# A place of its own for piece 0 of each weight slab, and another order of the update of f at the end of a pass

## The chip, the cores and the metric

The kernel runs on one core of a Trainium2 chip. The metric is the device time of one execution in microseconds (us); of several runs the median counts. TensorE (PE) multiplies matrices, VectorE (DVE) turns tiles and updates, ScalarE (ACT) copies and squares, SyncE (SP) issues the weight loads, and sixteen DMA engines carry them.

## What is computed

The input is group-normalised and convolved; the result, padded, is `flat_y`. Then five passes of gradient descent run against one large matrix `W_exp` of 8192 x 10368 fp32 numbers (340 MB), which is far too large to stay on the chip:

```python
def step(fy, _):
    r = flat_x - fy @ W_exp.T
    e = jnp.sqrt(jnp.sum(r * r))
    grad = -(r / e) @ W_exp
    return (fy - LR * grad, e)
flat_y, energies = jax.lax.scan(step, flat_y, None, length=NUM_ITERS)
opt = flat_y.reshape(B, C_OUT, HP, HP)[:, :, P:-P, P:-P]
return opt + _conv(x, Wbyp, 0)
```

`flat_y` has 32 rows (the batch) of 10368 numbers. `NUM_ITERS` is 5, so the matrix has to be read five times. The outer function adds `x` to this.

## The kernel before

**Tiling.** A pass reads the rows of `W_exp` in 43 steps: first a head of 128 rows, then 42 slabs of 192 rows. The 10368 columns are cut into four quarters that lie on four groups of 32 partitions, so a slab is 128 partitions wide and six tiles (`XS = 6`; four in the head) deep. It is loaded as six pieces: four of 512 columns (pieces 0 to 3, of `w_pieces` or `head_pieces`, 1536 KB each in a slab and 1024 KB in the head), one of 288 (piece 4, `w_left`) and one of 256 (piece 5, `w_right`).

**One step.** For each slab, DVE turns the pieces chunk by chunk into `wT` (function `turn`, line 384; ten chunks, two for each of pieces 0 to 3, one for each of pieces 4 and 5). PE multiplies the turned chunks with `fT` (`product1`, line 522), which gives `y`; ACT copies `y`, PE folds it (line 533), DVE turns the fold into `sT` (line 405). In the following step PE multiplies `sT` with the slab as it was loaded and adds it to the gradient that stays in PSUM: `product2` (line 545) for pieces 0 to 3, which ends with the semaphore `main_done`, and `product2_last` (line 557) for pieces 4 and 5, which ends with `last_done`. So a slab is needed until the middle of the step after its own.

**Buffers and loads.** There are two buffers, `slab[0]` and `slab[1]`, each as large as a slab, and the steps take them in turn. SP issues the loads of a step (`load_step`, line 218) when the step before last has freed the buffer: it waits for `main_done`, issues pieces 0 to 3 (`split=4`), waits for `last_done`, issues pieces 4 and 5. For slab 2 of a pass the split is 2, as the head's smaller pieces lie closer together than those of a slab.

**The end of a pass** (`pass_end`, on DVE line 413 and on PE line 581). After the last slab's products the gradient lies in six PSUM banks in another order than `fT`. DVE turns the four main banks into `gT` (line 429) and the last two into `gT_last` (line 433); PE moves both back through `fold` (lines 595 and 603); DVE then updates `fT` piece by piece (`step_f`, line 445), each with a wait on `g_moved`. In between DVE turns the chunks 0 to 9 of the next pass's head (`turn_after`), and PE starts the head's `product1` for a piece as soon as its update is done (`f_ready`). PE and DVE run their instructions strictly in the order in which they are written; nothing reorders them. `gT` and `gT_last` use the columns of `wT` that belong to chunks 8 and 9, so these two chunks can be turned only after the moves.

The code of the loop over the slabs stands once; the steps around the end of a pass are written out for every pass.

Of the kernel before, what the change touches and what calls it, by code (L numbers as in the profile page):

```python
# [11 lines left out]
PASSES, LR = 5, 0.01  # L12
# [7 lines left out]
QUADS = 4  # L20
# [40 lines left out]
def build(nc, x_in, wff_in, wbyp_in, w_pieces, w_left, w_right, head_pieces, head_left, head_right, out):  # L61
# [4 lines left out]
    with ExitStack() as ctx:  # L66
# [7 lines left out]
        slab = [slabs[:, i * XS * QUARTER:(i + 1) * XS * QUARTER] for i in range(BUFS)]  # L74
# [18 lines left out]
        room, at = slab[1], 0  # L93

        def carve(cols):
            nonlocal at
            at += cols
            assert at <= XS * QUARTER
            return room[:, at - cols:at]
# [20 lines left out]
        end_room = slab[1]  # L120
# [69 lines left out]
        def piece_of(b, n, xs=XS):  # L190

            return slab[b][:, xs * STARTS[n]:xs * (STARTS[n] + WIDTHS[n])]
# [4 lines left out]
        @block.sync  # L197
        def _(sp):
            def load_piece(s, b, n):
                source = w_pieces[s, n] if n < 4 else (w_left, w_right)[n - 4][s]  # L200
                nc.sync.dma_start(piece_of(b, n), source).then_inc(landed[b][n], 16)  # L201

            def load_head(b, n):
                source = head_pieces[0, n] if n < 4 else (head_left, head_right)[n - 4][0]
                nc.sync.dma_start(piece_of(b, n, HEAD_XS), source).then_inc(landed[b][n], 16)
# [3 lines left out]
            for n in range(PIECES):  # L209
                load_head(0, n)  # L210
# [4 lines left out]
            for n in range(PIECES):  # L215
                load_piece(0, 1, n)

            def load_step(S, load, split=4):

                sp.wait_ge(main_done, S - 1)  # L220
                for n in range(split):
                    load(n)
                sp.wait_ge(last_done, S - 1)
                for n in range(split, PIECES):
                    load(n)

            def load_slab(m, S, b, split=4):
                load_step(S, lambda n: load_piece(m - 1, b, n), split)

            for p in range(PASSES):  # L230
                first, b = p * STEPS, p % 2
                if p > 0:
                    load_step(first, lambda n: load_head(b, n))
                    load_slab(1, first + 1, 1 - b)

                load_slab(2, first + 2, b, split=2)
                load_slab(3, first + 3, 1 - b)
                with sp.Fori(0, SLABS // 2 - 2) as i:
                    for j in range(2):
                        load_slab(i * 2 + (4 + j), i * 2 + (first + 4 + j), (b + j) % 2)  # L240
                load_slab(SLABS, first + SLABS, b)
# [100 lines left out]
        def _(dve):  # L342
# [30 lines left out]
            def turn(S, n, b, loads, xs=XS, free=False):  # L373
# [9 lines left out]
                of = piece_of(b, piece, xs).rearrange("p (x i a) -> p x i a", x=xs, a=Q)[:, :, at:at + blocks]  # L383
                nc.vector.transpose(to, of).then_inc(t_ready, 1)  # L384

            for n in range(EARLY):
                turn(0, n, 0, 1, HEAD_XS, free=True)
# [19 lines left out]
            def step(S, b, loads, xs_last=XS):  # L407
                turn(S, 0, b, loads)
                turn_s(S - 1, 1 - b, xs_last)
                for n in range(1, CHUNKS):  # L410
                    turn(S, n, b, loads)

            def pass_end(p):
# [3 lines left out]
                def turn_after(*chunks):  # L417
                    if not final:
                        for n in chunks:
                            turn(after, n, 1 - b, after // 2 + 1, HEAD_XS)  # L420
# [5 lines left out]
                turn_after(2, 3, 4)  # L426
# [33 lines left out]
            for n in range(EARLY, CHUNKS):  # L460
                turn(0, n, 0, 1, HEAD_XS, free=True)
            for p in range(PASSES):
                first = p * STEPS
                step(first + 1, 1 - p % 2, (first + 1) // 2 + 1, HEAD_XS)
                with dve.Fori(0, SLABS // 2 - 1) as i:
                    for j in range(2):
                        step(i * 2 + (first + 2 + j), (p + j) % 2, i + ((first + 2 + j) // 2 + 1))
                step(first + SLABS, p % 2, (first + SLABS) // 2 + 1)
                pass_end(p)
# [10 lines left out]
        def _(pe):  # L480
# [56 lines left out]
            def product2(b, xs=XS, first=False, final=False):  # L537


                for x in range(xs):  # L540
                    for n in range(4):
                        for q in range(QUADS):
                            rows = slice(q * Q, (q + 1) * Q)
                            at = (2 * x + q % 2) * B
                            last = nc.tensor.matmul(g_bank[q][n * B:(n + 1) * B, :], sT[rows, at:at + B],  # L545
                                                    piece_of(b, n, xs)[rows, x * BANK:(x + 1) * BANK],
                                                    start=first and x == 0, stop=final and x == xs - 1)
                last.then_inc(main_done, 1)

            def product2_last(b, xs=XS, first=False, final=False):  # L550

                for x in range(xs):
                    for h in range(2):
                        for pair in range(2):
# [4 lines left out]
                                                    piece_of(b, 4 + h, xs)[rows, at:at + HALVES[h]],  # L559
# [3 lines left out]
            def step(S, b, loads_of_next, xs_last=XS, xs_next=XS, first=False):  # L563
# [3 lines left out]
                product2(1 - b, xs_last, first)  # L567
                product2_last(1 - b, xs_last, first)
# [12 lines left out]
            def pass_end(p):  # L581
# [3 lines left out]
                product2(b, final=True)  # L585
                pe.wait_ge(e_sum, p + 1)
                nc.tensor.matmul(e_sum_at[b], quarter_ones[:, :], e_col[:, 0:1], start=True, stop=True).then_inc(e_total, 1)
                product2_last(b, final=True)
# [24 lines left out]
            for p in range(PASSES):  # L613
                first = p * STEPS
                first_step(p)
                step(first + 1, 1 - p % 2, (first + 2) // 2 + 1, HEAD_XS, first=True)
                with pe.Fori(0, SLABS // 2 - 1) as i:
                    for j in range(2):
                        if j == 0:
                            step(i * 2 + (first + 2), p % 2, i + ((first + 3) // 2 + 1))  # L620
                        else:
                            step(i * 2 + (first + 3), 1 - p % 2, i + ((first + 4) // 2 + 1))
                step(first + SLABS, p % 2, (first + STEPS) // 2 + 1, XS, HEAD_XS if p < PASSES - 1 else 0)
                pass_end(p)

# [36 lines left out]
```

## Time and profile before

| what | us |
|---|---|
| median of 3 runs | 4182.23 (4179.77 to 4184.98) |
| the profiled execution, its own time | 4180.52 |
| its span, first to last instruction | 4178.7 |
| PE busy (matmul) | 3956.2 (95%) |
| DVE busy | 3816.6 (91%) |
| ACT busy | 207.7 (5%) |
| DMA share over most of the span | 0.9 or more in nearly every slice |

Three engines are nearly full at once: PE, DVE and the DMA engines. A mean over the span doesn't tell which of them sets the time; it has to be read for one stretch at a time, and there the question is which wait ends last. The span is divided by four ends of passes into five similar parts, and in the page's forty slices the moved bytes fall below 400 GB/s at the start, at the four ends of passes and at the end of the program. The granted clock of TensorE was 0.997 of its full 2.4 GHz.

### The profile page before, as it was taken

To read this page: it belongs to the slowest core of one execution; us is meant where nothing else is said; L and a number is where in the kernel's file an instruction comes from. 1 tells how busy PE (TensorE), PEld (TensorE's weight loads), DVE (VectorE), ACT (ScalarE), POOL (GpSimd) and SP (SyncE) were. 2 spreads that over 40 slices of the span, in tenths; PEclk is the share of its full clock that TensorE was granted. 3 is DMA by queue.
4 is the path that set the end of the run, shared out by engine and by line. 5 is a ranking of instruction groups with operands and counts; after the bars stand their busy time and mean duration, and the time that the engine had idled before them with its cause. 6 is when DMAs were issued, how large, how long until landed. Compare 5 with 4: busy or idle time off the path is not lost.

```text
span 4178.7 us, 189148 instructions
## 1 busy us (share of the span) xinstructions
PE 3956.2 (95%) x87698; PEld 2530.2 (61%) x87698; DVE 3816.6 (91%) x2473; ACT 207.7 (5%) x656; POOL 6.5 (0%) x13
## 2 busy tenths in 40 slices
PE   4999999999999999999999999999999999999998
PEld 2666666656666666566666665666666656666665
DVE  5999999989999999899999998999999889999997
ACT  0000000000000000000000000000000000000000
POOL 0000000000000000000000000000000000000000
PEclk9999999999999999999999999999999999999999
DMA  8999999999999999999999999999999999999997
GB/s 276 420 422 423 423 423 422 423 382 420 423 423 423 423 423 423 379 422 423 423 423 423 422 422 375 422 424 422 423 422 423 399 389 422 423 422 423 422 423 298
DMA packets 204538, 1717.56 MB, mean 411 GB/s; under 512 B 24896, under 2 KB 37920, under 8 KB 93984
## 3 DMA queue, kind: packets, MB, share of 16 engines
q1 hardware_dynamic: 186672, 1701.92, 97.6%
q10 hardware_dynamic: 17776, 14.25, 1.4%
q8 instruction: 80, 1.31, 0.1%
q14 instruction: 10, 0.08, 0.0%
HBM read 1711.60 MB, written 4.47 MB: 411 GB/s over the span
## 4 chain that ended last, share of the span: by engine, by line
PE 44%; DMA 41%; DVE 10%; issue 3%; SPq 0%; DVEq 0%; ACT 0%; ACTq 0%; POOL 0%; POOLq 0%
DMA slab<-w_pieces 41%; PE bank L545 33%; DVE wT L384 10%; PE bank L522 9%; PE bank L557 2%; PE bank L533 1%; SPq L201 0%; DVE fT L445 0%; DVEq L380 0%; DVE wT L429 0%; ACT y_sb L323 0%; ACTq L310 0%; DMA slab<-f_scratch 0%; PE bank L495 0%; DVE sT L405 0%
## 5 line engine op out<-in xcount | busy, mean ns | idle before, releaser
L384 DVE STREAM_TRANSPOSE wT<-slab 128x1536 f32<-128x1536 f32 (+2 forms) x2150 | 3671.5, 1755 | 251.6 <-DMA slab<-w_pieces 246.4
L522 PE MATMUL bank<-wT,fT 128*32 128x192 f32 (+1 forms) x34830 | 1618.9, 327 | 122.8 <-DVE wT L384 100.1
L522 PEld LDWEIGHTS bank<-wT,fT 128*32 128x32 f32 x34830 | 1124.9, 110 | 611.9 <-DVE wT L384 228.9
L545 PE MATMUL bank<-slab,sT 32*32 32x512 f32 x40960 | 1420.6, 597 | 13.2 <-issue 9.7
L545 PEld LDWEIGHTS bank<-slab,sT 32*32 32x32 f32 x40960 | 756.1, 103 | 547.9 <-issue 280.2
L557 PE MATMUL bank<-slab,sT 64*64 64x256 f32 (+1 forms) x10240 | 670.0, 394 | 1.4 <-issue 1.2
L557 PEld LDWEIGHTS bank<-slab,sT 64*64 64x64 f32 x10240 | 460.0, 133 | 278.3 <-issue 180.0
L323 ACT ACTIVATE y_sb<-bank 128x192 f32<-128x192 f32 (+1 forms) x215 | 70.9, 330 | 3478.5 <-PE bank L522 3478.5
L533 PE MATMUL bank<-y_sb,fold_to 128*128 128x192 f32 (+1 forms) x860 | 196.3, 351 | 26.4 <-ACT y_sb L323 1.0
L533 PEld LDWEIGHTS bank<-y_sb,fold_to 128*128 128x128 f32 x860 | 133.3, 189 | 106.4 <-ACT y_sb L323 106.3
L405 DVE STREAM_TRANSPOSE sT<-bank 128x384 f32<-128x384 f32 (+1 forms) x215 | 117.6, 547 | 44.5 <-PE bank L533 44.2
L326 ACT ACTIVATE squares<-sT 128x384 f32<-128x384 f32 (+1 forms) x215 | 112.0, 521 | 384.2 <-DVE sT L405 384.2
L509 PE MATMUL bank<-x_rows,minus_fold 128*32 128x192 f32 (+1 forms) x430 | 104.7, 325 | 1.7 <-DVE bank L397 1.4
L509 PEld LDWEIGHTS bank<-x_rows,minus_fold 128*32 128x32 f32 x430 | 47.2, 110 | 24.8 <-issue 2.9
L495 PE MATMUL bank<-slab,y_sb 128*32 128x512 f32 x96 | 13.0, 709 | 42.4 <-POOL slab L269 42.4
L326 ACT ACTIVATION_READ_ACCUMULATOR squares<-sT (+1 forms) x215 | 40.1, 187 | 0.0
L495 PEld LDWEIGHTS bank<-slab,y_sb 128*32 128x32 f32 x96 | 3.7, 127 | 50.8 <-issue 50.8
L392 DVE TENSOR_TENSOR slab<-bank,slab 128x512 f32<-128x512 f32 x4 | 2.8, 692 | 26.9 <-PE bank L502 26.8
L429 DVE STREAM_TRANSPOSE wT<-bank 128x512 f32<-128x512 f32 x20 | 12.5, 685 | 14.3 <-PE bank L545 14.3
L445 DVE SCALAR_TENSOR_TENSOR fT<-bank,e_col,fT 128x512 f32<-128x512 f32 (+2 forms) x30 | 18.3, 647 | 0.4 <-PE bank L595 0.2
L399 DVE STREAM_TRANSPOSE fT<-slab 128x2592 f32<-128x2592 f32 x1 | 2.9, 2879 | 8.1 <-DMA slab<-f_scratch 8.1
L371 DVE MEMSET slab<- 32x9216 f32 x1 | 7.7, 7738 | 2.0 <-issue 2.0
(45 smaller groups left out, 49.5 us busy)
## 6 DMA issues: line engine op xcount, KB each, us to landing
slab<-w_pieces SPq DMA_DIRECT2D x840, 1536.0 KB, 12.7
slab<-w_left SPq DMA_DIRECT2D x210, 864.0 KB, 19.5
slab<-w_right SPq DMA_DIRECT2D x210, 768.0 KB, 20.9
slab<-head_pieces SPq DMA_DIRECT2D x20, 1024.0 KB, 10.4
x_rows<-xn_scratch ACTq DMA_DIRECT2D x210, 24.0 KB, 5.4
slab<-xn_scratch ACTq DMA_DIRECT2D x3, 1024.0 KB, 12.5
slab<-head_left SPq DMA_DIRECT2D x5, 576.0 KB, 13.5
slab<-head_right SPq DMA_DIRECT2D x5, 512.0 KB, 14.3
```

Source lines behind the costliest of these rows:

```text
L323: nc.scalar.activation(y_sb[:, 0:xs * Q], y_bank[b][:, 0:xs * Q], ACT.Copy).then_inc(y_copied, 1)
L326: nc.scalar.activation(squares[:, 0:xs * 2 * B], sT[:, 0:xs * 2 * B], ACT.Square, accum_out=energy[:, bass.ds(m, 1)]).then_inc(squared, 1)
L384: nc.vector.transpose(to, of).then_inc(t_ready, 1)
L405: nc.vector.transpose(sT[:, 0:cols], y_bank[b][:, 0:cols]).then_inc(s_ready, 1)
L429: nc.vector.transpose(gT[:, q * BANK:(q + 1) * BANK], g_bank[q][:, :]).then_inc(g_turned, 1)
L445: nc.vector.scalar_tensor_tensor(here, g_bank[n][:, 0:cols], e_col[:, 3:4], here, ALU.mult, ALU.add).then_inc(f_ready, 1)
L495: last = nc.tensor.matmul(banks[r][k * C:(k + 1) * C, :], wff[:, kh, :], x_shift[:, b0:b0 + CONV_IMAGES, kh * H:kh * H + HW], start=(kh == ...
L509: nc.tensor.matmul(y_bank[b][0:B, 0:xs * Q], minus_fold[:, :], x_rows[:, b, 0:xs * Q], start=True, stop=False)
L522: done = nc.tensor.matmul(y[k * B:(k + 1) * B], fT[:, block * B:(block + 1) * B], turned[:, i * rows:(i + 1) * rows], start=(0 < block < Q ...
L533: last = nc.tensor.matmul(to[:, half], fold_to[:, half].rearrange("p q b -> p (q b)"), y_sb[:, 0:xs * Q], start=True, stop=True)
L545: last = nc.tensor.matmul(g_bank[q][n * B:(n + 1) * B, :], sT[rows, at:at + B], piece_of(b, n, xs)[rows, x * BANK:(x + 1) * BANK], start=f ...
L557: last = nc.tensor.matmul(g_bank[4 + pair][2 * h * B:2 * (h + 1) * B, 0:HALVES[h]], sT[rows, 2 * x * B:2 * (x + 1) * B], piece_of(b, 4 + h ...
```

## The change

It has two halves.

The first gives piece 0 of the slabs two places of its own: `first_piece[0]` for even slabs and `first_piece[1]` for odd ones, behind two buffers `rest[0]` and `rest[1]` that hold pieces 1 to 5. The sum of the sizes is what it was. In a run of slabs nothing changes by it. At the end of a pass the head, and only the head, lies in `rest` alone (its pieces 0 to 3 and 5 in the room of a slab's pieces 1 to 3, its piece 4 in that of piece 4). So piece 0 of slab 1 needs no buffer of the last slab any more, and SP issues it right behind the head; piece 0 of slab 2 goes right behind slab 1. SP now waits for `main_done` and `last_done` both ahead of the head's first piece.

The second half reorders the end of a pass. On DVE the chunks 5 and 6 of the head are turned ahead of the gradient's turns, the turns of the last two banks come behind the first two updates, and an update of a main piece waits for the move of that piece alone (`g_moved` counts five steps for each pass in place of two). On PE the sixteen moves of the main pieces run piece by piece, and the moves of the last pieces (`move_last`) stand behind the first four chunks of the head's `product1`.

```diff
         slabs = sb("slab", [P, BUFS * XS * QUARTER])
-        slab = [slabs[:, i * XS * QUARTER:(i + 1) * XS * QUARTER] for i in range(BUFS)]
+        REST = XS * (QUARTER - BANK)
+        FIRST = XS * BANK
+        rest = [slabs[:, i * REST:(i + 1) * REST] for i in range(BUFS)]
+        first_piece = [slabs[:, BUFS * REST + i * FIRST:BUFS * REST + (i + 1) * FIRST] for i in range(BUFS)]
...
-        def piece_of(b, n, xs=XS):
-
-            return slab[b][:, xs * STARTS[n]:xs * (STARTS[n] + WIDTHS[n])]
+        def piece_of(p, b, n, xs=XS):
+
+            if xs == HEAD_XS:
+
+                at = XS * (STARTS[4] - BANK) if n == 4 else xs * (STARTS[4] if n == 5 else STARTS[n])
+                assert n == 4 or at + xs * WIDTHS[n] <= XS * (STARTS[4] - BANK)
+                return rest[b][:, at:at + xs * WIDTHS[n]]
+            if n == 0:
+                return first_piece[(b - p) % 2]
+            return rest[b][:, XS * (STARTS[n] - BANK):XS * (STARTS[n] + WIDTHS[n] - BANK)]
...
                 if p > 0:
-                    load_step(first, lambda n: load_head(b, n))
-                    load_slab(1, first + 1, 1 - b)
-
-                load_slab(2, first + 2, b, split=2)
-                load_slab(3, first + 3, 1 - b)
+
+                    sp.wait_ge(main_done, first - 1)
+                    sp.wait_ge(last_done, first - 1)
+                    load_head(p, b)
+                    load_piece(1, p, 1 - b, 0)
+
+                    sp.wait_ge(main_done, first)
+                for n in range(1, 4):
+                    load_piece(1, p, 1 - b, n)
+                if p > 0:
+                    sp.wait_ge(last_done, first)
+                for n in range(4, PIECES):
+                    load_piece(1, p, 1 - b, n)
+                load_piece(2, p, b, 0)
+
+                sp.wait_ge(main_done, first + 1)
+                for n in range(1, 3):
+                    load_piece(2, p, b, n)
+                sp.wait_ge(last_done, first + 1)
+                for n in range(3, PIECES):
+                    load_piece(2, p, b, n)
+                load_slab(3, first + 3, p, 1 - b)
...
-                turn_after(2, 3, 4)
+                turn_after(2, 3, 4, 5, 6)
                 dve.wait_ge(main_done, last + 1)
                 for q in range(QUADS):
                     nc.vector.transpose(gT[:, q * BANK:(q + 1) * BANK], g_bank[q][:, :]).then_inc(g_turned, 1)
-                turn_after(5)
-                dve.wait_ge(last_done, last + 1)
-                for h in range(2):
-                    nc.vector.transpose(gT_last[:, h * HALVES[0]:(h + 1) * HALVES[0]],
-                                        g_bank[4 + h][:, 0:HALVES[0]]).then_inc(g_turned, 1)
...
-                    dve.wait_ge(g_moved, p * 2 + (2 if n >= 4 else 1))
+                    dve.wait_ge(g_moved, p * 5 + (5 if n >= 4 else n + 1))
...
                 step_f(0)
                 step_f(1)
-                turn_after(6)
+                dve.wait_ge(last_done, last + 1)
+                for h in range(2):
+                    nc.vector.transpose(gT_last[:, h * HALVES[0]:(h + 1) * HALVES[0]],
+                                        g_bank[4 + h][:, 0:HALVES[0]]).then_inc(g_turned, 1)
                 step_f(2)
-                turn_after(7)
                 step_f(3)
 
+                turn_after(7, 8)
                 step_f(4)
-                turn_after(8)
                 step_f(5)
                 turn_after(9)
...
                 for n in range(CHUNKS):
+                    if n == 4 and p > 0:
+                        move_last(p - 1)
                     pe.wait_ge(f_ready, p * 6 + (PIECE_OF[n] + 1))
                     product1(S, n, b, HEAD_XS)
...
-                for q in range(QUADS):
-                    for n in range(4):
+                for n in range(4):
+                    for q in range(QUADS):
                         done = nc.tensor.matmul(g_bank[n][q * Q:(q + 1) * Q, :], fold[n * Q:(n + 1) * Q, :],
                                                 gT[n * Q:(n + 1) * Q, q * BANK:(q + 1) * BANK], start=True, stop=True)
-                done.then_inc(g_moved, 1)
+                    done.then_inc(g_moved, 1)
...
```

How DVE's instructions stand at the end of a pass before, from the turn of the last slab's `sT` on (128x4x8x32 is a turned chunk of the head, 128x512 and 128x288 from a bank are the turns of the gradient, SCALAR_TENSOR_TENSOR is an update of `fT`):

```order
L405 STREAM_TRANSPOSE sT<-bank 128x384
L384 STREAM_TRANSPOSE wT<-slab 128x4x8x32 x2
L425 TENSOR_REDUCE e_col<-energy 128x1
L384 STREAM_TRANSPOSE wT<-slab 128x4x8x32 x3
L429 STREAM_TRANSPOSE wT<-bank 128x512 x4
L384 STREAM_TRANSPOSE wT<-slab 128x4x8x32
L433 STREAM_TRANSPOSE wT<-bank 128x288 x2
L436 RECIPROCAL e_col<-e_col 128x1
L438 TENSOR_SCALAR e_col<-e_col 128x1
L445 SCALAR_TENSOR_TENSOR fT<-bank,e_col,fT 128x512 x2
L384 STREAM_TRANSPOSE wT<-slab 128x4x8x32
L445 SCALAR_TENSOR_TENSOR fT<-bank,e_col,fT 128x512
```

The same stretch of DVE in the changed kernel:

```order
L431 STREAM_TRANSPOSE sT<-bank 128x384
L410 STREAM_TRANSPOSE wT<-slab 128x4x8x32 x2
L451 TENSOR_REDUCE e_col<-energy 128x1
L410 STREAM_TRANSPOSE wT<-slab 128x4x8x32 x5
L455 STREAM_TRANSPOSE wT<-bank 128x512 x4
L457 RECIPROCAL e_col<-e_col 128x1
L459 TENSOR_SCALAR e_col<-e_col 128x1
L466 SCALAR_TENSOR_TENSOR fT<-bank,e_col,fT 128x512 x2
L473 STREAM_TRANSPOSE wT<-bank 128x288 x2
L466 SCALAR_TENSOR_TENSOR fT<-bank,e_col,fT 128x512 x2
L410 STREAM_TRANSPOSE wT<-slab 128x4x8x32
L410 STREAM_TRANSPOSE wT<-slab 128x4x9x32
```

Two turned chunks moved from behind the gradient's turns to ahead of them, and the two turns of 288 columns moved behind the first two updates.

On PE, the same place before, from the moves of the main pieces (512 columns) and of the last pieces (288 and 256) to the head's `product1`:

```order
L595 MATMUL bank<-wT,fold 32x512 x16
L603 MATMUL bank<-wT,fold 32x288 x2
L603 MATMUL bank<-wT,fold 32x256 x2
L603 MATMUL bank<-wT,fold 32x288 x2
L603 MATMUL bank<-wT,fold 32x256 x2
L522 MATMUL bank<-wT,fT 32x128 x81
```

And on PE now:

```order
L620 MATMUL bank<-wT,fold 32x512 x16
L545 MATMUL bank<-wT,fT 32x128 x32
L630 MATMUL bank<-wT,fold 32x288 x2
L630 MATMUL bank<-wT,fold 32x256 x2
L630 MATMUL bank<-wT,fold 32x288 x2
L630 MATMUL bank<-wT,fold 32x256 x2
L545 MATMUL bank<-wT,fT 32x128 x49
```

The eight moves of the last pieces now stand behind 32 of the 81 matmuls of the head's `product1`.

## Rows read from the trace of the kernel before

**Rows 1.** Table of stretches: start and end, length, engines' busy time, clock, DMA share, GB/s

```profile
813.40:832.30 18.90, 18.25 (x416) 11.75 (x412) 17.59 (x12) 0.95 (x3) 0.00 (x0) 1.00 1.01 422
880.00:888.00 8.00, 8.00 (x177) 4.76 (x160) 6.47 (x8) 0.17 (x1) 0.00 (x0) 1.00 0.41 138
925.00:930.00 5.00, 4.42 (x68) 2.47 (x61) 5.00 (x4) 0.00 (x0) 0.00 (x0) 1.00 0.65 209
```

**Rows 2.** Timeline of SP's issues around the first pass's end: start, length, what

```profile
865.59 2.31 SPq L205 DMA_DIRECT2D slab<-head_pieces  x4
868.69 0.33 SPq L205 DMA_DIRECT2D slab<-head_left  x1
...
884.83 1.90 SPq L201 DMA_DIRECT2D slab<-w_pieces  x4
```

**Rows 3.** Timeline of DVE there, merged; in brackets idle time before, and releaser

```profile
877.50 2.33 DVE L384 STREAM_TRANSPOSE wT<-slab 128x1024 f32<-128x1024 f32 x2
...
884.84 2.51 DVE L429 STREAM_TRANSPOSE wT<-bank 128x512 f32<-128x512 f32 x4 [1.53 <-PE bank L545]
887.27 1.20 DVE L384 STREAM_TRANSPOSE wT<-slab 128x1024 f32<-128x1024 f32 x1
888.40 0.80 DVE L433 STREAM_TRANSPOSE wT<-bank 128x288 f32<-128x288 f32 x2
889.13 0.12 DVE L436 RECIPROCAL e_col<-e_col 128x1 f32<-128x1 f32 x1
...
889.51 1.41 DVE L445 SCALAR_TENSOR_TENSOR fT<-bank,e_col,fT 128x512 f32<-128x512 f32 x2
890.83 1.24 DVE L384 STREAM_TRANSPOSE wT<-slab 128x1024 f32<-128x1024 f32 x1
891.99 0.71 DVE L445 SCALAR_TENSOR_TENSOR fT<-bank,e_col,fT 128x512 f32<-128x512 f32 x1
892.62 1.23 DVE L384 STREAM_TRANSPOSE wT<-slab 128x1024 f32<-128x1024 f32 x1
893.78 1.14 DVE L445 SCALAR_TENSOR_TENSOR fT<-bank,e_col,fT 128x512 f32<-128x512 f32 x2
894.83 1.37 DVE L384 STREAM_TRANSPOSE wT<-slab 128x1152 f32<-128x1152 f32 x1
...
896.48 2.89 DVE L384 STREAM_TRANSPOSE wT<-slab 128x1024 f32<-128x1024 f32 x2
...
900.01 16.87 DVE L384 STREAM_TRANSPOSE wT<-slab 128x1536 f32<-128x1536 f32 x10
```

**Rows 4.** Timeline of PE there, merged

```profile
885.04 3.13 PE L557 MATMUL bank<-slab,sT 64*64 64x288 f32 x48
888.10 1.17 PE L595 MATMUL bank<-wT,fold 32*32 32x512 f32 x32
...
906.74 1.67 PE L557 MATMUL bank<-slab,sT 64*64 64x288 f32 x24 [1.06 <-issue]
...
915.28 0.86 PE L522 MATMUL bank<-wT,fT 128*32 128x192 f32 x16 [0.50 <-DVE wT L384]
```

**Rows 5.** The same DVE place at the ends of passes 2 and 3

```profile
1701.29 1.31 DVE L429 STREAM_TRANSPOSE wT<-bank 128x512 f32<-128x512 f32 x2 [1.72 <-PE bank L545]
2520.39 0.72 DVE L429 STREAM_TRANSPOSE wT<-bank 128x512 f32<-128x512 f32 x1 [2.75 <-PE bank L545]
```

**Rows 6.** View of line 595: count, duration in ns (least, median, most)

```profile
L595 PE MATMUL bank<-wT,fold x160: 587/598/612, 888.1 to 4162.8; 32*32 32x512 f32 x160
```

**Rows 7.** Timeline of PE and DVE at the end of the last pass

```profile
4162.17 1.17 PE L595 MATMUL bank<-wT,fold 32*32 32x512 f32 x32
4163.57 3.54 DVE L445 SCALAR_TENSOR_TENSOR fT<-bank,e_col,fT 128x512 f32<-128x512 f32 x6 [0.17 <-PE bank L595]
```

**Rows 8.** Page: DMA queue of code (packets, MB); issues (KB each, us to landing)

```profile
q8 instruction: 80, 1.31, 0.1%
...
slab<-head_pieces SPq DMA_DIRECT2D x20, 1024.0 KB, 10.4
```

More of the change, by code:

```diff
@@ L90, in build @@
         gn_sd = sb("gn_sd", [P, 3, XTILES])
-        room, at = slab[1], 0
+        room, at = slabs[:, REST:], 0
         def carve(cols):
@@ L97, in carve @@
             at += cols
[L98 removed]
+            assert at <= REST + 2 * FIRST
             return room[:, at - cols:at]
@@ L117, in build @@
         gT_last = room[:, QUADS * BANK:QUADS * BANK + 2 * HALVES[0]]
-        end_room = slab[1]
+        end_room = rest[1]
         f_rows = end_room[:, 0:QUARTER]
@@ L214, in _, with load_slab @@
             sp.wait_ge(res_stored, 16 * QUADS)
-            for n in range(PIECES):
-                load_piece(0, 1, n)
-            def load_step(S, load, split=4):
+            load_piece(1, 0, 1, 0)
+            def load_slab(m, S, p, b):
                 sp.wait_ge(main_done, S - 1)
-                for n in range(split):
-                    load(n)
+                for n in range(4):
+                    load_piece(m, p, b, n)
                 sp.wait_ge(last_done, S - 1)
[L224 to L228, printed above, removed]
+                for n in range(4, PIECES):
+                    load_piece(m, p, b, n)
             for p in range(PASSES):
@@ L371, in _, with turn @@
             nc.vector.memset(x_shift[K * C:P], 0.0).then_inc(rows_zeroed, 1)
-            def turn(S, n, b, loads, xs=XS, free=False):
+            def turn(p, S, n, b, loads, xs=XS, free=False):
                 piece = PIECE_OF[n]
@@ L382, in turn @@
                 to = chunk_of_wT(n, xs).rearrange("p (i x d) -> p x i d", x=xs, d=Q)
-                of = piece_of(b, piece, xs).rearrange("p (x i a) -> p x i a", x=xs, a=Q)[:, :, at:at + blocks]
+                of = piece_of(p, b, piece, xs).rearrange("p (x i a) -> p x i a", x=xs, a=Q)[:, :, at:at + blocks]
                 nc.vector.transpose(to, of).then_inc(t_ready, 1)
             for n in range(EARLY):
-                turn(0, n, 0, 1, HEAD_XS, free=True)
+                turn(0, 0, n, 0, 1, HEAD_XS, free=True)
             dve.wait_ge(x_images_in, 16 * QUADS)
@@ L405, in turn_s, with step @@
                 nc.vector.transpose(sT[:, 0:cols], y_bank[b][:, 0:cols]).then_inc(s_ready, 1)
-            def step(S, b, loads, xs_last=XS):
-                turn(S, 0, b, loads)
+            def step(p, S, b, loads, xs_last=XS):
+                turn(p, S, 0, b, loads)
                 turn_s(S - 1, 1 - b, xs_last)
                 for n in range(1, CHUNKS):
-                    turn(S, n, b, loads)
+                    turn(p, S, n, b, loads)
             def pass_end(p):
@@ L419, in turn_after @@
                         for n in chunks:
-                            turn(after, n, 1 - b, after // 2 + 1, HEAD_XS)
+                            turn(p + 1, after, n, 1 - b, after // 2 + 1, HEAD_XS)
                 turn_s(last, b)
@@ L460, in _ @@
             for n in range(EARLY, CHUNKS):
-                turn(0, n, 0, 1, HEAD_XS, free=True)
+                turn(0, 0, n, 0, 1, HEAD_XS, free=True)
             for p in range(PASSES):
                 first = p * STEPS
-                step(first + 1, 1 - p % 2, (first + 1) // 2 + 1, HEAD_XS)
+                step(p, first + 1, 1 - p % 2, (first + 1) // 2 + 1, HEAD_XS)
                 with dve.Fori(0, SLABS // 2 - 1) as i:
                     for j in range(2):
-                        step(i * 2 + (first + 2 + j), (p + j) % 2, i + ((first + 2 + j) // 2 + 1))
-                step(first + SLABS, p % 2, (first + SLABS) // 2 + 1)
+                        step(p, i * 2 + (first + 2 + j), (p + j) % 2, i + ((first + 2 + j) // 2 + 1))
+                step(p, first + SLABS, p % 2, (first + SLABS) // 2 + 1)
                 pass_end(p)
@@ L558, in product2_last, with step @@
                                                     sT[rows, 2 * x * B:2 * (x + 1) * B],
-                                                    piece_of(b, 4 + h, xs)[rows, at:at + HALVES[h]],
+                                                    piece_of(p, b, 4 + h, xs)[rows, at:at + HALVES[h]],
                                                     start=first and x == 0, stop=final and x == xs - 1)
                 last.then_inc(last_done, 1)
-            def step(S, b, loads_of_next, xs_last=XS, xs_next=XS, first=False):
+            def step(p, S, b, loads_of_next, xs_last=XS, xs_next=XS, first=False):
                 fold_y(S - 1, 1 - b, xs_last)
                 product1(S, 0, b, with_s=True)
-                product2(1 - b, xs_last, first)
-                product2_last(1 - b, xs_last, first)
+                product2(p, 1 - b, xs_last, first)
+                product2_last(p, 1 - b, xs_last, first)
                 for n in range(1, CHUNKS):
@@ L615, in _ @@
                 first_step(p)
-                step(first + 1, 1 - p % 2, (first + 2) // 2 + 1, HEAD_XS, first=True)
+                step(p, first + 1, 1 - p % 2, (first + 2) // 2 + 1, HEAD_XS, first=True)
                 with pe.Fori(0, SLABS // 2 - 1) as i:
```

40 lines of the change are left out of this document (22 added, 18 removed).

## The prediction, as it was put on record

> **What bounds the kernel now.** I read the table of stretches first, then the timelines of SP, DVE and PE around the end of the first pass. In the middle of a pass the DMA engines set the time: the stretch 813.40 to 832.30 moves 422 GB/s at a DMA share of 1.01, so the loads have no gap there [rows 1]. At the end of a pass they do have gaps. Between 880 and 888 only 138 GB/s are moved, which loses 8.00 x (1 - 138/422) = 5.4 us; between 925 and 930 it is 209 GB/s, which loses 5.00 x (1 - 209/422) = 2.5 us [rows 1]. The first gap lies around 884.83, when SP may issue slab 1 at last, since the last slab has just left its buffer [rows 2]. The question is what the loads wait for. In the first gap DVE waits for PE (1.53 us ahead of its gradient turns at 884.84, "<-PE"), not for data, and from there to the ten turns that begin at 900.01 and take 16.87 us without a break no DVE row names a DMA as its releaser [rows 3]. PE in turn waits for DVE at the end of that step (0.50 us at 915.28, "<-DVE wT") [rows 4]. So from 884.84 to about 917 the chain runs through DVE, with its data at hand. The buffer for slab 3 comes free at the end of this chain, and that is the second gap. From there on the loads run without a break again. So **what counts is when DVE gets through its list after 884.84**; every us saved there brings the issue of slab 3 forward by a us, and with it the rest of the DMA-bound pass.
>
> **The early piece 0.** It is 1536 KB, that is 1.573 MB / 422 GB/s = 3.73 us of loads [rows 1]. They move from behind 884.83 into the first gap, which shrinks from 5.4 us to about 1.7. But no turn between 884.84 and 917 waits for data [rows 3], and slab 3 is still issued only when PE has finished slab 1. The loads run dry earlier there, and the second gap grows from 2.5 to about 6.2 us. I take **0** for this half; its bounds are 0 and a gain of 3.73 us at each of four ends. In the first pass the piece of slab 2 comes early too; that stands within the same bound, and I take 0 again.
>
> The head pays for it: its first piece now waits for `last_done` as well and is issued at about 868.69 instead of 865.59, 3.10 us later [rows 2]. The cover is the queue of the last slab, which is still being moved then. The head is 5.31 MB (four pieces of 1024 KB [rows 8], one of 576 and one of 512), or 12.6 us at 422 GB/s. The gap around 884 holds 5.4 empty us between 880 and 888, so the head's bytes ended at about 881 to 882.6; they began near 869 to 870, when the later issue comes too. What would be exposed without that cover is bounded by 3.1 us; I take 0. The split of slab 2's loads (pieces 1 and 2, then 3 to 5) changes no wait on this chain.
>
> **The end of a pass on DVE, step by step.** I set t = 0 at 884.84, where the main sums are ready. Before, the last head chunk begins at 896.48 [rows 3] and lasts what a chunk of this size takes from start to start, 891.99 - 890.83 = 1.16 us. It ends at t = 12.80.
>
> After the change:
> - Chunks 5 and 6 come first: 2 x 1.16 = 2.32 us. DVE was idle for 1.53 us there, so they overrun by 0.79. The four gradient turns take 887.27 - 884.84 = 2.43 us and end at t = 3.22 [rows 3].
> - PE's moves cannot start before `product2_last` is through, at 888.10 or t = 3.26 [rows 4], so the overrun costs nothing. At the ends of passes 2 and 3 DVE idles 1.72 and 2.75 us [rows 5], which covers more of it, and the moves start no sooner for that.
> - The update of piece 0 needs the first four of the sixteen moves. One move's record lasts 0.598 us [rows 6] and the sixteen take 1.17 [rows 4], so the starts spread over 0.57 us; the fourth lies about 0.11 behind the first and ends at 3.26 + 0.11 + 0.60 = 3.97. In the last pass, where DVE does wait for these moves, it starts 0.23 us behind their end: 4163.57 - (4162.17 + 1.17) [rows 7]. So the first update starts at t = 4.20; meanwhile the reciprocal and the scale (889.51 - 889.13 = 0.38) are hidden.
> - From there the rest stands back to back, with the starts of before as durations [rows 3]: two updates 1.32, the turns of the last banks 0.73, three updates 0.63 + 1.05, chunk 7 1.16, chunk 8 and the last update 1.65, chunk 9 1.16. Sum 7.70; end at t = 11.90.
>
> So DVE is 12.80 - 11.90 = **0.90 us** earlier at each end. The bounds: if the first move counted only with all sixteen (1.17 us and 0.23 behind it, t = 4.66) it is 0.44; if the early turns were saved whole, 2.32. I take 0.90, as it is built from the rows that stand nearest. The moves of the last pieces now stand behind four chunks of the head on PE; they need `gT_last` (t = 6.25) and are wanted by the update of piece 4 at t = 9.9, so they are covered by 3 us; without that cover they would cost their own half of 1.17 us.
>
> At the four ends this is 4 x 0.90 = 3.6 us. The last pass has no head behind it. There the updates start earlier by 4163.57 - (4162.17 + 0.71 + 0.23) = 0.46, and the turns of the last banks, 0.73, which stood in PE's shadow, now stand between them: 0.2 to 0.3 us lost. Total **-3.4 us**: 4180.52 becomes 4177.1 for the profiled execution, and the median of the runs, 4182.23, becomes **4178.8**. The two lie 1.7 us apart, so half of what I forecast is within the spread of the runs.
>
> **Rivals.**
>
> *The loads were the bound after all.* If some turn of slabs 1 or 2 does depend on the landing, the first gap is worth 3.73 us at each end, 14.9 in all, on top of the rest: 4163.9. For it speaks that DMA is the full engine in mid-pass; against it that no DVE row from 884.84 to 917 has a DMA as its releaser [rows 3]. The Trainium skill, "Perfetto Trace Analysis", section "Identifying Performance Opportunities", says to look for gaps on the most contended engine and that a gap which repeats can mean that there isn't enough SBUF for the next tile. By that rule this change, which finds room for one piece more, would take the 14.9 us. The trace agrees that the gap repeats and not that it is the bound. Chance 0.08.
>
> *Code for PE comes late through busy rings.* The steps at the end of a pass are written out, so their instructions have to be brought in: 80 packets, 1.31 MB, on a queue of their own [rows 8], through the same DMA engines. At 906.74, with the rings full again, PE restarted after 1.06 us in which it waited for nothing but "issue" [rows 4]; inside the gap around 884 there is no such row. Filling the gap may bring such a stop to `product2_last` or the moves, ahead of the first update. One for each end takes 1.06 - 0.90 = 0.2 us more than the reorder gives, 4183 in all; two or three cost up to 3 x 1.06 - 0.90 = 2.3 each, 4191.4. It decides from 0.9 us of stop per end. The Trainium skill, "Runtime: NRT & Kernel Launch", section "Instruction fetch mechanics", calls the crossing of a block of code mostly hidden; by it this rival would be worth 0, and the 1.06 us do not agree. Chance 0.20, of which 0.05 above 4190.6.
>
> *The head comes late.* SP's new wait holds the head back by 3.10 us [rows 2]. A head piece lands 10.4 us behind its issue in the median [rows 8], most of it behind other loads. If that wait does not shrink, the first piece lands at 868.69 + 10.4 = 879.1, and DVE wants it at 877.50 [rows 3]: 1.6 us, up to 3.1, at each of four ends. From 4178.8 + 6.4 to 4178.8 + 12.4, so 4185 to 4191. It decides at a landing after 877.50. Against it: the pieces ahead of it in the queue are the same. Chance 0.07, of which 0.03 above 4190.6.
>
> *It does nothing*: PE, not DVE, sets the pace from 884 to 926, the 0.90 us are waited off, and the time stays at 4182. Chance 0.15.
>
> **How the numbers follow.** The forecast, a gain from the reorder alone, has 0.50; its time is the predicted one. About 0.06 of it (nearly 2.32 us saved at each end), and the 0.08 of the first rival, lie beyond 8.4 us, which is 0.2% and about what a measurement of this kernel can tell from no change (below 4173.9). So faster 0.14, slower 0.05 + 0.03 = 0.08, and 0.78 between. For the range I leave out the first rival and the upper parts of the two slow ones: 4171 (the reorder with 2.32 saved at each end, 9.3 us, and two more of spread) to 4188.
>
> **What would show it.** Right: in the profile after, the first update starts about 4.2 us behind the gradient's first turn would have stood ready, and the last head chunk ends near 11.9; the first gap of the loads shrinks to 2 us and the one before slab 3 grows to about 6. Wrong: a second gap that does not grow while the first one shrinks; PE rows with "issue" inside `product2_last` or the moves; a head turn with a DMA as its releaser; PE no longer waiting for DVE at the end of slab 1's step, which would mean that the bound had passed to PE.

## The result and the profile after

| | before | after |
|---|---|---|
| median (us) | 4180.87 (12 runs, 4177.76 to 4184.98) | 4172.67 (12 runs, 4169.84 to 4177.12) |
| ratio | 1 | 0.9982, interval 0.9974 to 0.9990 |
| profiled execution, its span | 4180.52, 4178.7 | 4175.3, 4173.2 |

The change saves 8.2 us. That is just under the 8.4 us which the prediction took for what can be told from no change, yet the interval of the ratio lies clear of 1. Run again on another chip it saved 4.5 us (experiment 8). The forecast was a gain of 3.4 us, with a range of 4171 to 4188 that holds the measured time. The question is whether the 8.2 us come from where the 3.4 were expected. Ratios, and the medians of the kernels under test, are of executions in the fast state alone; the profiled one of experiment 7 took 7662.93 us, so its trace can't be read beside the others.

Of the page, the span and the row of moved bytes in the forty slices, then the code queue and the landing of the head's pieces:

```profile
span 4173.2 us, 189152 instructions
...
GB/s 279 416 423 423 422 423 423 423 389 420 423 423 422 423 423 422 378 421 423 422 423 422 423 416 391 422 424 422 424 422 423 410 394 422 423 422 423 422 423 292
...
q8 instruction: 80, 1.31, 0.1%
...
slab<-head_pieces SPq DMA_DIRECT2D x20, 1024.0 KB, 9.8
```

Most slices between the ends of passes stay at 420 to 424 GB/s, and the code queue carries the same 80 packets as before [rows 8]. The head's pieces land 9.8 us behind their issue, 0.6 less than before.

The table of stretches of the kernel after, around the ends of passes 1 and 2 (start and end, length, busy us of PE, PEld, DVE, ACT, POOL, granted clock, DMA share, GB/s):

```profile
813.40:832.30 18.90, 18.28 (x416) 11.78 (x410) 17.60 (x12) 0.95 (x3) 0.00 (x0) 1.00 1.01 422
865.00:870.00 5.00, 5.00 (x104) 3.74 (x100) 4.74 (x4) 0.00 (x0) 0.00 (x0) 1.00 0.78 285
880.00:888.00 8.00, 7.36 (x174) 4.21 (x143) 6.75 (x10) 0.17 (x1) 0.00 (x0) 1.00 1.03 422
919.00:927.00 8.00, 7.87 (x196) 4.57 (x168) 8.00 (x6) 0.00 (x0) 0.00 (x0) 1.00 0.49 167
...
1738.00:1748.00 10.00, 10.00 (x251) 6.72 (x238) 10.00 (x7) 0.00 (x0) 0.00 (x0) 1.00 0.60 220
1758.00:1768.00 10.00, 9.26 (x202) 5.53 (x174) 10.00 (x7) 0.00 (x0) 0.00 (x0) 1.00 0.95 365
```

The gap around 884 is closed (422 where [rows 1] have 138), and the one before slab 3 has grown to 8.00 x (1 - 167/422) = 4.8 us, from 2.5. A new, small one stands at 865 to 870 (285 GB/s; 400 before), where the head now waits. At the end of pass 2 the same two stretches read, in the kernel before:

```profile
1738.00:1748.00 10.00, 9.98 (x234) 6.65 (x216) 10.00 (x7) 0.00 (x0) 0.00 (x0) 1.00 0.98 387
1758.00:1768.00 10.00, 8.60 (x194) 5.09 (x172) 10.00 (x7) 0.00 (x0) 0.00 (x0) 1.00 0.74 278
```

There the loads stopped late (1758 to 1768) and PE with them (8.60 of 10 us). After the change they stop ahead of that (1738 to 1748), while PE works through. The timeline of PE shows what happened to it. End of pass 2, from slab 1's `product2_last` to slab 2's `product2`, before:

```profile
1745.08 3.92 PE L522 MATMUL bank<-wT,fT 128*32 128x192 f32 x89
1749.96 2.60 PE L522 MATMUL bank<-wT,fT 128*32 128x192 f32 x57 [0.96 <-issue]
...
1755.02 6.42 PE L545 MATMUL bank<-slab,sT 32*32 32x512 f32 x174
1762.84 1.10 PE L545 MATMUL bank<-slab,sT 32*32 32x512 f32 x18 [1.40 <-issue]
```

The same stretch after:

```profile
1745.58 6.36 PE L545 MATMUL bank<-wT,fT 128*32 128x192 f32 x146
...
1754.40 6.42 PE L568 MATMUL bank<-slab,sT 32*32 32x512 f32 x174
1761.57 1.10 PE L568 MATMUL bank<-slab,sT 32*32 32x512 f32 x18 [0.74 <-issue]
```

Before, PE stops twice with nothing to wait for but "issue", 2.36 us in all; after, once, for 0.74. No load explains this: in that stretch DVE waits only for PE (2.56 us at 1753.94 before, 1.00 us at 1753.32 after). What the stops do follow is the code. The trace has every packet of the code queue, each one block of 16 KB. Before, such packets start at 1747.54 and 1760.52, and PE goes on 1.49 and 1.21 us behind their ends. After, blocks come at 1739.34 and 1742.99, in the open gap, and PE has no stop until 1761.57, which is 1.36 us behind the end of the block of 1759.15. In the 100 us around each of the four ends of passes the two kernels together have 35 PE rows with 0.2 us or more of "issue", and 34 of them end 1.2 to 1.6 us behind the end of a code packet. So it is the rival about PE's code, with the other sign.

To see where each kernel gains, the three steps around an end of pass are measured from the start of the last matmul of one `product2` row to that of the next, and averaged over the four ends:

| us per end | last slab to head | head to slab 1 | slab 1 to slab 2 |
|---|---|---|---|
| before | 20.51 | 20.57 | 21.28 |
| after | 21.02 | 19.95 | 19.56 |
| after, run again | 20.83 | 20.01 | 19.38 |

Most of the gain stands in the third step (1.7 us per end), where the prediction had the loads run without a break. At its single ends it took 19.08, 22.30, 21.94 and 21.79 before and takes 19.06, 20.07, 20.72 and 18.38 now. The prediction was read from end 1, the one end where this step had nothing to lose: there the stop, the 1.06 us of [rows 4], came one step earlier, in the second (21.72 before, 20.58 now). The first step has become 0.5 us longer.

The table is of one execution each, and the steps next to these three give a part back: over fourteen steps, from three ahead of them on, the change is 1.50 us per end ahead of the kernel before, where the three alone gain 1.83.

### The profile page after: what moved, and what is told of

It is laid out like the page before. It is cut to its first block, busy times and chain, and to the rows that moved or that the text cites. A ratio compares the mean times of both kernels' runs of the same rounds, so it can differ in the third digit from the quotient of the medians.

```text
span 4173.2 us, 189152 instructions
## 1 busy us (share of the span) xinstructions
PE 3953.1 (95%) x87698; PEld 2534.6 (61%) x87698; DVE 3816.2 (91%) x2473; ACT 208.1 (5%) x656; POOL 6.5 (0%) x13
## 4 chain that ended last, share of the span: by engine, by line
PE 45%; DMA 42%; DVE 10%; issue 3%; SPq 0%; DVEq 0%; ACT 0%; ACTq 0%; POOL 0%; POOLq 0%
DMA slab<-w_pieces 42%; PE bank L568 33%; DVE wT L410 9%; PE bank L545 8%; PE bank L580 2%; PE bank L556 1%; SPq L214 0%; DVEq L406 0%; DVE fT L466 0%; ACT y_sb L349 0%; DMA slab<-f_scratch 0%; ACTq L336 0%; PE bank L620 0%; PE bank L518 0%; DVE sT L431 0%
## 5 line engine op out<-in xcount | busy, mean ns | idle before, releaser
L568 PE MATMUL bank<-slab,sT 32*32 32x512 f32 x40960 | 1416.8, 597 | 14.9 <-issue 11.4
```

## Experiments

Three theories went to the chip. **A**: the forecast, that DVE's list after the main sums sets the time and an early piece is worth nothing. **B**: the loads set it, and each us of loads moved into a gap counts. **C**: the code of the written-out steps comes late through full rings (the queues of the DMA engines, which the weight loads keep filled), and what counts is which code falls into a gap of the loads.

**1. The order alone.** The new order on DVE and PE, with the buffers and loads of before:

```diff
-                turn_after(2, 3, 4)
+                turn_after(2, 3, 4, 5, 6)
...
-                    dve.wait_ge(g_moved, p * 2 + (2 if n >= 4 else 1))
+                    dve.wait_ge(g_moved, p * 5 + (5 if n >= 4 else n + 1))
```

> The kernel before with the second half of the change alone: the new order of DVE and PE at the end of a pass; buffers and loads as before. Theory A (DVE's list after the main sums sets the time, the early piece is worth nothing): nearly all of the measured gain of 8.2 us, so 0.998 of the time before. Theory B (the loads set it): at most the 3.4 us of the reorder, 0.999. Theory C (TensorE's code arrives late through full rings, and what counts is which code falls into a gap of the loads): 3 to 5 us here, as the first gap stays open and code still arrives quickly there.

Measured 4179.29 against 4180.55, ratio 0.9994 (0.9985 to 1.0003): 1.3 us, not told from nothing, where A had 8.2 and C 3 to 5. Its steps are 19.86, 20.52 and 21.83. The first step does gain 0.65 us per end, and the third loses 0.55 of it. PE, end of pass 2:

```profile
1741.24 2.38 PE L554 MATMUL bank<-slab,sT 64*64 64x256 f32 x36 [0.82 <-issue]
...
1748.43 2.60 PE L519 MATMUL bank<-wT,fT 128*32 128x192 f32 x57 [0.96 <-issue]
...
1761.31 1.10 PE L542 MATMUL bank<-slab,sT 32*32 32x512 f32 x18 [1.40 <-issue]
```

The two stops of before stand there to the hundredth, and ahead of them a third, of 0.82 us, which the kernel before doesn't have at that place. The third step of this end takes 23.10 us where before had 22.30: PE arrived earlier and waited for its code.

**2. The places alone.** The change without the new order: the places and the early loads, with `turn_after`, `step_f` and the moves as before.

```diff
-                turn_after(2, 3, 4, 5, 6)
+                turn_after(2, 3, 4)
...
-                    dve.wait_ge(g_moved, p * 5 + (5 if n >= 4 else n + 1))
+                    dve.wait_ge(g_moved, p * 2 + (2 if n >= 4 else 1))
```

> The changed kernel with the old order of DVE and PE at the end of a pass: places and early loads of piece 0 alone. Theory A: 0 us against the kernel before, 1.000. Theory B: 5 us faster or more, up to 14.9. Theory C: between -4 and +4 us: code is late in the first gap, which is now full, and sooner in the second, which is now wider; its rows show the spacing of the code blocks.

4176.21 against 4180.55, 0.9988 (0.9979 to 0.9997): 4.3 us. Steps 20.54, 20.55, 19.34: of the three, the third has the whole gain, and over fourteen steps 1.16 us per end remain of it, 4.6 us at the four ends. So the half to which the prediction gave 0 carries half of the 8.2 us, or nearly all of the 4.5, and theory A falls.

**3. Nothing early.** Places and new order, but piece 0 of slabs 1 and 2 issued as late as before:

```diff
                     load_head(p, b)
-                    load_piece(1, p, 1 - b, 0)
 
                     sp.wait_ge(main_done, first)
+                    load_piece(1, p, 1 - b, 0)
...
-                load_piece(2, p, b, 0)
-
                 sp.wait_ge(main_done, first + 1)
-                for n in range(1, 3):
+                for n in range(0, 3):
```

> The changed kernel with its places and its order, but piece 0 of slab 1 issued only when the last slab's main products are done and piece 0 of slab 2 only when the head's are, as before. Theory A: the time of the changed kernel, 0.998 of before. Theory B: the gain falls to 3.4 us, 0.999. Theory C: the first gap is open again and the second small: like the run with the order alone.

4180.54 against 4180.55, 1.0002 (0.9993 to 1.0011). Everything is gone, and the third step is back at 22.15 us. It is the early issue that gains, not the other layout.

**4. A small piece.** The kernel after, with the early piece 0 of slab 1 cut to 256 of its 3072 columns (the rest isn't loaded): 4 x 3.73 x 11/12 = 13.7 us of loads less.

```diff
-                    load_piece(1, p, 1 - b, 0)
+                    nc.sync.dma_start(piece_of(p, 1 - b, 0)[:, 0:256], w_pieces[0, 0][:, 0:256]).then_inc(landed[1 - b][0], 16)
```

> The changed kernel, but at the four ends of passes the early piece 0 of slab 1 is cut to 256 of its 3072 columns, so 3.4 us of loads fall away at each end; the products of that piece use what lay there (part of the computation is left out). Theory A: the time of the changed kernel within 2 us, since loads are not waited for there. Theory B: 4 x 3.4 = 14 us faster than the changed kernel. Theory C: 2 to 8 us faster, since the rings are empty when code for the moves and the head is brought in; the spacing of code blocks around the main sums shrinks from about 7 us to 3.6.

4170.67 against 4180.55, 0.9975 (0.9965 to 0.9984): 9.9 us, some 2 more than the change itself gave (on another chip), of the 13.7 us more that B would have taken. B falls as the whole cause. The third step is unchanged (19.58), and the first, with room in the loads again, falls from 21.02 to 20.20.

**5. Only the second gap.** The kernel before, with piece 3 of slab 2 cut to 256 columns behind each end of a pass (the rest isn't loaded). Nothing else is touched:

```diff
-                load_slab(2, first + 2, b, split=2)
+                def load_cut(n):
+                    if p > 0 and n == 3:
+                        nc.sync.dma_start(piece_of(b, 3)[:, 0:256], w_pieces[1, 3][:, 0:256]).then_inc(landed[b][3], 16)
+                    else:
+                        load_piece(1, b, n)
+
+                load_step(first + 2, load_cut, 2)
```

> The kernel before, but after each of the four ends of passes piece 3 of slab 2 is cut to 256 of its 3072 columns (its products use what lay there; part of the computation is left out). The first gap stays as it was and the second gets 3.4 us wider. Theory A: the time of before. Theory B: 14 us faster. Theory C: 6 to 10 us faster, and all of it in the step from slab 1's main products to slab 2's, which goes from 21.3 us to about 19.5; the two steps ahead of it stay.

4172.97 against 4179.51, 0.9984 (0.9975 to 0.9993): 6.5 us. The steps are 20.38, 20.38 and 19.50: the third goes from 21.28 to 19.50, the value that it has after the change, and the other two move by 0.13 and 0.19. The stretch and PE at the end of pass 2:

```profile
1738.00:1748.00 10.00, 10.00 (x232) 6.95 (x221) 10.00 (x6) 0.00 (x0) 0.00 (x0) 1.00 0.71 274
```

```profile
1743.08 6.36 PE L528 MATMUL bank<-wT,fT 128*32 128x192 f32 x146
...
1759.23 1.10 PE L551 MATMUL bank<-slab,sT 32*32 32x512 f32 x18 [0.90 <-issue]
```

With room in the loads ahead of slab 3 (274 GB/s where before had 387) the stop of 0.96 us is gone and the other is down from 1.40 to 0.90, with PE's code and order of before and its first gap still open. Two blocks of code now come 3.50 us apart, at 1737.03 and 1740.53, where before they came 7.03 apart, at 1740.51 and 1747.54. This run alone can't keep B out, as it leaves out loads too, though B had 14 us here; with experiments 3 and 4, and with stops that end behind packets of code, it leaves C.

**6. The head early.** The kernel after, with the head's pieces 0 to 3 waiting for `main_done` alone, as before the change, and `last_done` waited for ahead of its piece 4:

```diff
                 for n in range(PIECES):
+                    if n == 4 and p > 0:
+                        sp.wait_ge(last_done, p * STEPS - 1)
...
-                    sp.wait_ge(last_done, first - 1)
                     load_head(p, b)
```

> The changed kernel with the head issued on main_done again (all but its piece 4, which waits for last_done), 3.1 us sooner; piece 0 of slab 1 still behind it. Theory A: the time of the changed kernel, since nothing waits for the head. Theory C: up to 3 us more of the idle time of the rings goes from the last slab's step to the second gap, where it serves the code of slab 2's and slab 3's steps: 0 to 6 us faster than the changed kernel; slower if the code of the moves needed the early idle time.

4170.51 against 4179.51, 0.9977 (0.9969 to 0.9986): 9.0 us, the fastest whole kernel of the study, though its interval overlaps that of the change. Its first step is 19.95 us where the change has 21.02, and the stretch from 865 to 870 is full again (416 GB/s). With the order of before and this early head (the edits of 2 and 6 together):

> The places and the early head, with the old order of DVE and PE at the ends of passes. Against the same with the new order it gives the price of the order alone. Theory A: 3.6 us slower than the early head with the new order. Theory C: 0 to 3 us slower; the step from the last main products to the head's is 20.2 us here and 19.7 with the new order where no code is late.

4173.10 against 4179.71, 0.9985 (0.9976 to 0.9994): 6.6 us; steps 20.49, 20.42, 19.34. Beside 6 its first step is 0.54 longer: with the head early, the new order is worth in this step about what it was in 1 (0.65).

**7. One more piece early.** Number 6, with piece 5 of slab 2 issued behind the head's turns too (a wait of SP for `t_used`), so that the second gap opens wider:

```diff
                 load_piece(2, p, b, 0)
+                if p > 0:
+                    sp.wait_ge(t_used, first * CHUNKS + CHUNKS)
+                    load_piece(2, p, b, 5)
```

> The kernel with the early head, and with piece 5 of slab 2 issued ahead of the rest of it, as soon as the head's chunks are used (its place is free then): 0.79 MB or 1.9 us of loads move from the second gap's far side to ahead of the head's products. Theory B: 0 to 7 us faster than the early head alone. Theory C: the second gap gets 1.9 us wider and the step from slab 1's to slab 2's products a little shorter, at most 1 us per end, but it is near its floor of 18.4 to 19.1 already: 0 to 4 us faster.

4171.98 against 4179.71, 0.9980 (0.9971 to 0.9989): 7.7 us, no further gain to be seen, and why not is open.

**8. The change again, and the turns put back.** The change itself on another chip, beside a version with chunks 5 and 6 turned behind the gradient's turns:

```diff
-                turn_after(2, 3, 4, 5, 6)
+                turn_after(2, 3, 4)
                 dve.wait_ge(main_done, last + 1)
...
+                turn_after(5, 6)
                 dve.wait_ge(e_root, p + 1)
```

> The changed kernel as it is, on the same chip as the three runs that follow. All theories: 0.998 of the time before, between 0.9974 and 0.999.

> The changed kernel with the head's chunks 5 and 6 turned behind the gradient's turns instead of ahead of them; all else as changed. Theory A: DVE's list after the main sums gets 1.5 to 2.3 us longer at each end, of which up to 0.6 was waiting for the moves: 4 to 8 us slower than the changed kernel. Theory C: where TensorE waits for code in that step the longer list is hidden: 0 to 4 us slower.

4175.25 (0.9990, 0.9981 to 0.9999) and 4174.99 (0.9989, 0.9980 to 0.9998) against 4179.71. The early turns are worth nothing that can be measured; A had 4 to 8 us for them. DVE of the second, end of pass 3:

```profile
2516.16 2.51 DVE L455 STREAM_TRANSPOSE wT<-bank 128x512 f32<-128x512 f32 x4 [2.48 <-PE bank L569]
2518.59 2.33 DVE L410 STREAM_TRANSPOSE wT<-slab 128x1024 f32<-128x1024 f32 x2
...
2521.19 1.41 DVE L467 SCALAR_TENSOR_TENSOR fT<-bank,e_col,fT 128x512 f32<-128x512 f32 x2
```

The first update starts at t = 5.03 (2521.19 - 2516.16), 0.57 later than in the change (below), and the time is the same.

**9. The code shifted.** If blocks of code count, shifting them must show. The kernel has waiting instructions at PE's start already (two for each count of `FILL`); now 128 more stand there, in the change and in the kernel before:

```diff
-FILL = [71, 12, 12, 12, 12]
+FILL = [135, 12, 12, 12, 12]
```

> The changed kernel with 128 more waits in TensorE's program ahead of its first matmul, where it is idle anyway: the same work, but every 256-instruction block of code after them starts half a block elsewhere. Theories A and B: the time of the changed kernel within 1 us. Theory C: another time, by 2 to 8 us either way, with the stops of TensorE in other steps.

> The kernel before with the same 128 waits ahead of TensorE's first matmul. Theories A and B: the time of before within 1 us. Theory C: another time, by 2 to 8 us either way.

4288.55 (ratio 1.0255, 1.0239 to 1.0271) and 4296.54 (1.0282, 1.0268 to 1.0295) against 4179.51: 109 and 117 us slower, far off what was expected. The code queue of the two, after shifted and before shifted:

```profile
q8 instruction: 180, 2.95, 0.3%
```

```profile
q8 instruction: 198, 3.24, 0.3%
```

And the timeline of PE in the loop of the first pass, after shifted:

```profile
180.48 1.64 PE L556 MATMUL bank<-y_sb,fold_to 128*128 128x192 f32 x4 [5.24 <-issue]
...
186.62 6.43 PE L568 MATMUL bank<-slab,sT 32*32 32x512 f32 x175 [1.09 <-issue]
```

100 and 118 packets more mean that code which came in once is fetched again in the loop, and a fetch behind full rings stops PE for 5.24 us here, and for 6.9 us at the longest. By the packets' times 99 of the 100 come in eleven groups of nine, nine groups in the loop of the first pass and two in that of the second; of the 118 it is 117 in thirteen groups, nine and four. Why the loops of the later passes stay in place is open.

## Why the prediction was right and where it failed

- **"From there on the loads run without a break again"**, and the early piece 0 taken as **0**: wrong, and the step that mattered. Slab 2's step, the first time through the loop, has code to bring in. Around the ends of passes of the kernel before, the packets of the code queue, blocks of 16 KB, come mostly 6 to 7 us apart, and 3.4 to 3.7 us apart in seven places, all where at most 300 GB/s are moved. The early piece moves the open gap from the last slab's end to the place ahead of slab 3, where that code comes in: third step 21.28 to 19.56 us, 4.3 us of gain alone (experiment 2), nothing without it (3), and the step's whole gain by the gap alone (5). The value 0 was picked between 0 and 3.73 because no DVE row named a DMA; that argument looked at data and left out code.
- **The rival about PE's code** had the mechanism and the wrong sign: it saw only what filling the first gap would cost. That cost is real: stops that were not there or shorter before stand at the moves (one of the prediction's own signs of being wrong) and in the head's `product1`, two of them here, from the ends of passes 1 and 3 (timeline of PE, after):

```profile
887.39 1.15 PE L620 MATMUL bank<-wT,fold 32*32 32x512 f32 x32 [0.64 <-issue]
...
2529.90 2.25 PE L545 MATMUL bank<-wT,fT 128*32 128x128 f32 x69 [2.00 <-issue]
```

  The second ends 1.41 us behind a packet of code. The first ends 2.67 us behind one, so its cause is open. At the end of pass 2 the head's `product1` stops for 1.95 us, and in the stretch right behind the stop, 1712.10 to 1715.60, the granted clock is 0.51, nearly all of it at the lower of TensorE's two levels (1.2 GHz); before, it was 1.00 there, behind a stop of 0.97 us. In all the first step goes from 20.51 to 21.02, and the third gives back three times as much.
- **The gaps**: the first was to shrink to 1.7 and the second to grow to 6.2 us; they are 0 and 4.8. The direction held.
- **The later head, at 0**: issued at 868.00, 2.4 us later than before against 3.10 forecast; the cover did not hold (285 GB/s from 865 to 870), and with the wait undone the first step is 1.07 us shorter (experiment 6). In the whole time this is not settled: 9.0 us of gain with the early head, 8.2 and 4.5 with the change as it is, medians of different chips, with intervals that overlap.
- **DVE's list**: end of pass 3 (timeline of DVE, after):

```profile
2519.04 2.51 DVE L455 STREAM_TRANSPOSE wT<-bank 128x512 f32<-128x512 f32 x4 [0.22 <-PE bank L568]
...
2523.50 1.41 DVE L466 SCALAR_TENSOR_TENSOR fT<-bank,e_col,fT 128x512 f32<-128x512 f32 x2 [1.72 <-PE bank L620]
...
2526.87 2.50 DVE L410 STREAM_TRANSPOSE wT<-slab 128x1024 f32<-128x1024 f32 x2
2529.29 0.87 DVE L466 SCALAR_TENSOR_TENSOR fT<-bank,e_col,fT 128x288 f32<-128x288 f32 x2
2530.07 2.90 DVE L410 STREAM_TRANSPOSE wT<-slab 128x1024 f32<-128x1024 f32 x2
```

  The first update starts at t = 4.46 (4.20 forecast), and the last head chunk ends at 2530.07 + 1.16, t = 12.19 (11.90 forecast, 12.80 before). So 0.61 of the 0.90 us is there; the term missing is the first move, which the update saw 0.26 us later than worked out. Experiment 1 measures 0.65 us in the first step. That each of these us "brings the rest of the pass forward" is what failed: the third step gave 0.55 of them back.
- **The last pass**: 0.2 to 0.3 us lost were forecast; from the first gradient turn to the turn of `fT` it takes 4161.62 - 4152.73 = 8.89 us, where before had 4167.15 - 4158.91 = 8.24, so 0.65 are lost.
- **The loads as the bound**, 14.9 us: refuted by experiment 4, where 13.7 us less of loads gave some 2 us more.

That the time fell into the range was luck: the half that was put at 0 gave 4.3 us alone (experiment 2), and the half that was put at 3.4 gave 1.3 (experiment 1). The measured gain is 2.4 times the forecast on one chip and 1.3 times on another.

## What to carry to other kernels

Where code is written out and the DMA rings are full, as at the ends of passes here, a gap in the loads is not only lost bandwidth: it is when instructions came in quickly. Before closing such a gap or moving it, look for "issue" rows of PE in every step around it, at every repetition and not only at the first, and place the gap ahead of the step that has new code to fetch. An engine that gets through its list sooner gains nothing if the engine behind it then waits for its code.

## What was not expected of the hardware

A shift of PE's program by 128 instructions, without other work, cost 109 and 117 us of 4180 (2.6 and 2.8%), with 180 and 198 code packets in place of 80. The granted clock of TensorE fell with the long stops: table of stretches of the shifted change, ahead of the stop at 180, in it and behind it (columns as above, the clock third from the end):

```profile
165.00:176.20 11.20, 10.24 (x217) 7.21 (x196) 10.41 (x7) 0.33 (x1) 0.00 (x0) 1.00 1.02 424
176.20:183.00 6.80, 2.52 (x16) 1.82 (x20) 0.84 (x2) 0.14 (x1) 0.00 (x0) 0.68 0.99 408
183.00:192.00 9.00, 7.91 (x195) 3.73 (x189) 9.00 (x6) 0.47 (x2) 0.00 (x0) 0.86 0.49 196
```

PE is busy for 2.52 of 6.80 us in the stretch of the stop, and the clock granted is 0.68 there and 0.86 in the next, means over time at its two levels, 2.4 and 1.2 GHz. The four matmuls right behind the stop take 1.64 us, the same four in the timeline of the change without the shift 0.92: the late block of code cost 0.72 us more than its wait.
